# Attention: plain scores and maxima made two pairs of lines ahead, over 14 slots

**Profiler page.** How to read it: one execution, slowest core, us unless ns; L and a number is a source line. 1 busy time by engine, 2 the same in 40 slices (tenths; PEclk the granted TensorE clock), 3 DMA queues, 4 the chain that set the end, 5 groups by cost and what they waited for, 6 DMA issues and landing times. The chain is left out here.

```text
span 25288.9 us, 434296 instructions
## 1 busy us (share of the span) xinstructions
PE 20695.5 (82%) x97134; PEld 7732.7 (31%) x97134; DVE 22687.6 (90%) x27363; ACT 15629.2 (62%) x24791; POOL 20517.5 (81%) x18978
## 2 busy tenths in 40 slices
PE   7887788888888888887888888888778888888887
PEld 4444444443222222222222222222342222222222
DVE  7777777778999999999999999999869999999999
ACT  4554454523666666666666666666666666666666
POOL 5555555524999999998999999999748888888888
PEclk9998888899999999998888888888889999999999
DMA  5565788742111111111111111111241111111111
GB/s 84 85 87 81 78 80 80 76 95 75 35 36 36 36 35 36 36 36 35 39 39 39 39 39 39 40 38 39 81 152 33 33 33 33 33 32 33 33 33 31
DMA packets 1444661, 1295.88 MB, mean 51 GB/s; under 512 B 638384, under 2 KB 1060528, under 8 KB 1443312
## 3 DMA queue, kind: packets, MB, share of 16 engines
q1 hardware_dynamic: 1436384, 1259.61, 25.9%
q0 software_dynamic: 7056, 25.69, 0.2%
HBM read 303.02 MB, written 206.05 MB: 20 GB/s over the span
## 5 line engine op out<-in xcount | busy, mean ns | idle before, releaser
L442 POOL TENSOR_TENSOR chunked_hc<-chunked_hs,chunked_cc 128x512 f32<-128x512 f32 x3136 | 3935.3, 1274 | 586.0 <-PE chunked_psY L812 302.6
L442 POOL TENSOR_TENSOR backward_hc<-backward_hs,backward_cc 128x512 f32<-128x512 f32 x3136 | 3943.4, 1275 | 279.0 <-DVE backward_hs L661 254.7
L442 POOL TENSOR_TENSOR forward_hc<-forward_hs,forward_cc 128x512 f32<-128x512 f32 x3136 | 3926.6, 1273 | 178.0 <-DVE forward_hs L664 150.8
L664 DVE TENSOR_TENSOR_SCAN chunked_hs<-chunked_da,chunked_hs,chunked_psX 128x512 f32<-128x512 f32 x3136 | 3975.5, 1270 | 0.0
L661 DVE TENSOR_TENSOR_SCAN backward_hs<-backward_da,backward_hs,backward_psX 128x512 f32<-128x512 f32 x3136 | 3974.4, 1270 | 0.0
L664 DVE TENSOR_TENSOR_SCAN forward_hs<-forward_da,forward_hs,forward_psX 128x512 f32<-128x512 f32 x3136 | 3972.4, 1269 | 1.3
L561 ACT ACTIVATE backward_da<-backward_psD,backward_decay 128x512 f32<-128x512 f32 x3136 | 2079.2, 684 | 1142.0 <-PE backward_psD L791 1049.8
L561 ACT ACTIVATE forward_da<-forward_psD,forward_decay 128x512 f32<-128x512 f32 x3136 | 2078.3, 684 | 968.6 <-PE forward_psD L791 901.1
L649 DVE TENSOR_TENSOR chunked_psX<-chunked_bb,chunked_psX 128x512 f32<-128x512 f32 x3136 | 2120.4, 679 | 601.6 <-PE chunked_psX L799 576.5
L561 ACT ACTIVATE chunked_da<-chunked_psD,chunked_decay 128x512 f32<-128x512 f32 x3136 | 2068.0, 683 | 892.0 <-PE chunked_psD L791 740.2
L649 DVE TENSOR_TENSOR backward_psX<-backward_bb,backward_psX 128x512 f32<-128x512 f32 x3136 | 2111.4, 676 | 186.5 <-PE backward_psX L799 169.9
(11 more groups left out here) (344 smaller groups left out, 44664.3 us busy)
## 6 DMA issues: line engine op xcount, KB each, us to landing
ah_st<-ah_parts SPq DMA_DIRECT2D x1344, 112.0 KB, 4.7
av_st<-av_parts SPq DMA_DIRECT2D x1344, 112.0 KB, 4.7
forward_stack<-forward_parts SPq DMA_DIRECT2D x2352, 64.0 KB, 2.0
backward_stack<-backward_parts SPq DMA_DIRECT2D x2352, 64.0 KB, 2.0
chunked_stack<-chunked_parts SPq DMA_DIRECT2D x2352, 64.0 KB, 2.0
le_hin<-h_att SPq DMA_DIRECT2D x28, 1120.0 KB, 5.8
le_vin<-v_att SPq DMA_DIRECT2D x28, 1120.0 KB, 5.7
forward_xin<-x SPq DMA_DIRECT2D x98, 257.0 KB, 2.8
```

The lines of the kernel that those rows point to most:

```text
L442: eng.tensor_tensor(hc[:, u % SUMS, :], hs[:, u, :], cc[p][:, :], ALU.mult).then_inc(c_done, 1)
L664: eng.tensor_tensor_scan(hs[:, u, :], da[:, u % DECAYS, :], source[:, :], hs[:, u, T - 1:T], ALU.mult, ALU.add).then_inc(scan_done, 1)
```

**Old kernel.**

| what | value |
|---|---|
| median of 3 runs | 25265.36 us (25254.54 to 25265.38) |
| profiled execution, its own time | 25290.78 us |
| span of that execution | 25288.9 us |
| busy over the span: PE, DVE, ACT, POOL | 82%, 90%, 62%, 81% |
| row attention, 500 to 2300 us: PE, DVE, ACT, POOL busy | 1562.83, 1429.51, 970.50, 1016.43 us |
| column attention, 3000 to 4900 us: PE, DVE, ACT, POOL busy | 1580.99, 1462.26, 949.96, 1102.32 us |
| granted TensorE clock in these two stretches | 0.91, 0.87 |
| DMA share in these two stretches | 0.59, 0.79 |

**Task.**

```python
qkv = _conv1x1(x, qkv_v_w, qkv_v_b).reshape(b_, 3, HEADS, HD, h, w)
q, k, v = (qkv[:, 0], qkv[:, 1], qkv[:, 2])
bias_v = _tiled_bias(table_v[rel, S - 1, :], h // S)
scores = jnp.einsum('bhdiw,bhdjw->bhwij', q, k) * SCALE + bias_v[None, :, None]
attn = jax.nn.softmax(scores, axis=-1)
out_v = jnp.einsum('bhwij,bhdjw->bhdiw', attn, v).reshape(b_, c, h, w)
```

**Patch.** The plain scores and their maxima are made for pair `m + 2` instead of `m + 1`, from slot 2 to slot 15 instead of slots 0 to 8. Splitting the maxima of pair `m + 1` moves from slot 8 to slot 0, their transposition from slot 10 to 3, their copy from slot 9 to 4, and one normalisation from slot 8 to 5. The slots of the projections and parts, and the order of the DMAs, stay.

```diff
 ATTN_SLOTS = dict(
-    line1=0, queries=3, keys=7, values=9, line0=9, maxima=10,
+    line1=0, queries=3, keys=7, values=9, line0=9, maxima=3,
     queries_out=6, first=8, values_out=9, finish=10, second=12,
-    keys_out=7, split=8, norm1=8, rests=8, spread=9, third=11, norm0=15, scores=9)
+    keys_out=7, split=0, norm1=5, rests=8, spread=4, third=11, norm0=15, scores=2)
...
         def scored(u):
-            slots = at_slot["scores"]
-            return range(min(16, -(-16 * u // slots)), min(16, -(-16 * (u + 1) // slots)))
+            first = at_slot["scores"]
+            slots = 16 - first
+            return range(max(0, -(-16 * (u - first) // slots)), max(0, -(-16 * (u + 1 - first) // slots)))
...
                 for u in range(16):
-                    if has(m + 1):
+                    if u == at_slot["split"] and has(m + 1):
+                        split_maxima(m + 1)
+                    if has(m + 2):
                         for v in scored(u):
-                            maximum(m + 1, v)
+                            maximum(m + 2, v)
                     if u == at_slot["keys_out"] and has(m + 3):
                         keys(m + 3)
-                    if u == at_slot["split"] and has(m + 1):
-                        split_maxima(m + 1)
...
                     if has(m):
                         scores_t(m, q, u)
-                    if has(m + 1):
+                    if has(m + 2):
                         for v in scored(u):
-                            scores(m + 1, (q + 1) % STACKS, v)
+                            scores(m + 2, (q + 2) % STACKS, v)
```

**After the run.** New time over old: 1.1047, so slower.

The kernel with the change takes 27904.21 us, the median of 4 runs (27882.94 to 27916.15), against 25259.95 us before: a ratio of 1.1047, with a 95% interval of 1.1028 to 1.1067. That is 2644 us more.

What follows compares the result with a forecast made beforehand. A loop through TensorE, 12.2 us of stack DMA plus slot 2 to the end of the parts, sets a period of about 26 us: 112 x (4.6 + 2.8) = 830 us more, about 26,100 us, between 25,600 and 26,550.

Steps and rivals of the forecast that it cites:

- The new wait: Scores of pair m+2 in slot 2: TensorE arrives about 2017.0, the stack lands near 2022.7, so 5.7 us too early.
- The period as DMA plus the stretch from slot 2 to the next parts: Both attention phases: 12.2 us of DMA plus slot 2 to the end of the parts, a period of about 26 us.
- The stretch: TensorE from slot 2 to the end of the parts: 14.9 us before, taken as 13.5 to 14 us after.
- VectorE's order: Maxima on VectorE, on which TensorE waited, are thinned by the change; less waiting for them shortens the stretch from 14.9 us.
- the clock: A lower clock after each TensorE wait would add to the forecast time; no size given.
- The gain: TensorE's wait for the DMA of the maxima, about 1 us per pair in both attentions, goes.
- The way to the other side: Slots 13 to 1 stretch or parts come earlier, hiding the stack's landing: about 25,040 us; faster by over 0.2% had chance 0.10.

**Why the prediction had the sign right and the size wrong.**

The main cause of the 2644 us is a loop that the change closes. The scores of a pair now read its stack in slot 2 of the iteration that follows the making of its parts, while the 12 DMAs that fill the stack are still in flight; TensorE stands for them 7.5 us a pair (396.5 us in 53 pairs), and because every engine goes in program order, the parts of the next pair wait too. With the scores made from the previous pair's stack, which had landed an iteration earlier, and every instruction, slot and DMA kept, the kernel took 25649 us instead of 27904: the loop costs 2255 us.

- **The new wait.** The prediction said that the stack lands 12.2 us after the parts, that TensorE comes to slot 2 too early, and that the kernel gets slower. Right: scores start 12.8 us after the start of the DMAs in the pair read, and there is one wait in every pair.
- **The period as DMA plus the stretch from slot 2 to the next parts.** The form was right: 12.8 + 21.2 = 34.0 us, the measured period in both phases.
- **The stretch, the step that failed.** The prediction took the 14.9 us of before and made it 13.5 to 14, "with less waiting for maxima". It measured 21.2 us, and there lies nearly all of the gap from 26 to 34 us. Two terms were mis-sized: for the new order of the maxima the prediction took about 1 us off, where it took the stretch from 14.9 to 18.8 us; for the low clock it counted nothing, where it added 2.4 us.
- **First, VectorE's order.** The prediction read the spread maxima as relief. They come in turn with the normalisation in slot 5, the keys and the parts, and VectorE stands for ScalarE ahead of the latter (0.62 and 1.60 us) with maxima queued behind. There are only two buffers of scores, so TensorE stops as well. With that older stack, so with no wait for a stack, the stretch was still 18.8 us, and TensorE waited 4.4 us a pair for a maximum, against 0.7 before the change (60.8 us in 84 pairs). With the same older stack and the whole order of before, still two pairs ahead, that wait was 1.5 us, and the time went from 25649 to 25028 us: the new order costs 621 us by itself. That order also moves the transposition on TensorE and the split and copy of the maxima, and the shares of the single moves are not separated: with the older stack and only the scores and one normalisation put back, the split still in slot 0, the kernel took 25597 us, and in the pair read TensorE stood 2.32 us in slot 0.
- **Second, the clock.** The prediction named a lower clock after each wait and left it out of the sum. In one pair the granted clock was 0.66 during the wait (2012.6 to 2019.7 us) and 0.52 in the 5.6 us after it, which is about the lower of its two levels, 1.2 of 2.4 GHz, and the stretch was 2.4 us longer: the matmuls from slot 2 to the transposition took 5.33 us against 2.95 without the wait. Filling most of the wait with matmuls that nobody reads made the kernel 304 us faster: in 29 of 55 pairs of rows the queries after the wait then ran at their full rate (1.02 us), and the period was 30.8 us; in the other 26 they were slow (up to 1.86 us), and it was 34.0 us as without the filling. So the clock costs some 3.2 us in a pair where it falls. The Trainium skill, in TensorE: Matmul & The Clock Gate, section HAM oscillation, tells of a kernel in which each wait for a DMA let the clock fall, so that every next burst began slow. The trace of the changed kernel agrees: eight matmuls of the denominators took 0.98 us after the wait, and 0.58 without it.
- **The gain.** The prediction gave about 1 us a pair, and 25,040 us if nothing else came, for the vanished wait for the DMA of the maxima. With the order of before, two pairs ahead and no fresh stack to wait for, the kernel took 25028 us, 229 us less than before. The total came out, but it is not the vanished wait alone: in the rows TensorE's wait for a maximum grew from 0.7 to 1.5 us a pair, and the granted clock rose from 0.91 to 0.98, a term that the prediction did not have. That all this leaves about 1 us a pair is in part luck.
- **The way to the other side**, that the landing is hidden by the slots between, did not come about. It can be reached: with the scores in slots 8 to 15 the wait for the stack was 1.6 us in 75 pairs, but that kernel took 25683 us. There TensorE waited 2.8 us a pair for maxima (211.2 us in 75 pairs); that this is the same cost of the new order is argued, not shown.

From the kernel before to the changed one the steps are 25256 - 229 + 621 + 2255 = 27903 us. They are differences between four measured times, so the sum closes by construction and is no separate check. The split of the 2255 us between standing and low clock is an estimate from the rows: the period is 34.0 us, 30.8 us in pairs with the filled wait where the clock stayed up, and 24.0 us with the older stack (75 pairs in 1800 us), so some 3.2 of the 10.0 us are the clock and 6.8 the standing. A wait filled to its end in every pair was not tried.

**What to carry to other kernels.**

When work is moved a stage ahead in a software pipeline, look at what it reads: the slack of its inputs shrinks by that stage, and if a transfer no longer fits, the period is the transfer plus all that the blocked engine does until the next transfer can start. That second part is to be walked engine by engine in the new program order, not scaled from the old one: long operations between two members of a double-buffered pair stop the other engine (here TensorE, 4.4 us a pair). And a wait on TensorE can cost more than its length, where the matmuls after it run at the lower clock (here some 3.2 us a pair).

**What was not expected of the hardware.**

Adding 26 matmuls of 448 columns per pair, 5.08 us of work, in front of a wait shortened the whole kernel by 304 us. In the rows only about half of the pairs gained, and a hole of the same 2.81 us stands in pairs that gained and in pairs that did not. The DMAs' share in the rows fell from 0.59 to 0.37 while the kernel waited for them: a low share in a stretch is no sign that transfers do not bound it.
